# One-hots of a block's cells: two cells side by side instead of four, in rings of four buffers

**Profile.** How to read it: one execution, slowest core, us unless ns; L and a number is a source line. 1 busy time by engine, 2 the same in 40 slices (tenths; PEclk the granted TensorE clock), 3 DMA queues, 4 the chain that set the end, 5 groups by cost and what they waited for, 6 DMA issues and landing times.

```text
span 3824.5 us, 52926 instructions
## 1 busy us (share of the span) xinstructions
PE 3560.0 (93%) x18533; PEld 2890.9 (76%) x18533; DVE 1859.1 (49%) x5619; ACT 1086.6 (28%) x2821; POOL 2183.9 (57%) x2148
## 2 busy tenths in 40 slices
PE   6667999999999999989999999969999999899999
PEld 4644777777777777768888888858888887788887
DVE  7665666666666656644444444323333333323333
ACT  3363444444444444430000000001111011332323
POOL 6506666676676757757777777747777777000000
PEclk9788999999999999999999999989999999999999
DMA  6133666666665666666565555566656565444443
GB/s 194 50 113 117 188 194 188 185 194 190 191 189 183 191 195 190 184 188 182 174 179 178 175 177 178 158 207 179 179 182 181 178 183 151 135 150 171 168 157 112
DMA packets 323653, 655.88 MB, mean 171 GB/s; under 512 B 63162, under 2 KB 186262, under 8 KB 323388
## 3 DMA queue, kind: packets, MB, share of 16 engines
q1 hardware_dynamic: 218732, 369.66, 28.9%
q0 software_dynamic: 102720, 280.94, 26.2%
q10 hardware_dynamic: 1936, 1.84, 0.2%
HBM read 484.19 MB, written 168.01 MB: 171 GB/s over the span
## 4 chain that ended last, share of the span: by engine, by line
PE 77%; DMA 8%; DVE 8%; POOL 3%; issue 2%; ACT 2%; SPq 0%; DVEq 0%; ACTq 0%
PE PS L1688 20%; PE PS L1650 16%; PE PS L1710 13%; PE PS L1611 8%; DMA G<-T,idx 6%; PE PS L1600 5%; PE PS L1588 3%; POOL G L1765 3%; PE PS L1578 2%; PE PS L1479 2%; PE PS L1629 2%; PE PS L1480 2%; DVE soh L1139 1%; PE PS L1456 1%; DMA G<-in_x,srcN 1%
## 5 line engine op out<-in xcount | busy, mean ns | idle before, releaser
L1765 POOL DMA_INDIRECT G<-T,idx x2034 | 2067.4, 1016 | 1002.3 <-PE PS L1688 472.6
L1688 PE MATMUL PS<-G,M 128*128 128x256 f32 (+1 forms) x4068 | 1263.8, 393 | 79.2 <-DMA G<-T,idx 57.6
L1688 PEld LDWEIGHTS PS<-G,M 128*128 128x128 f32 x4068 | 741.7, 196 | 261.8 <-issue 49.7
L1650 PE MATMUL PS<-H,aw 128*128 128x256 f32 x3332 | 913.8, 382 | 6.6 <-DMA aw<-AW 6.6
L1043 DVE TENSOR_SCALAR M<-iot,dlo,wD 128x128 f32<-128x128 f32 x1152 | 414.9, 367 | 728.1 <-PE PS L1688 724.7
L1650 PEld LDWEIGHTS PS<-H,aw 128*128 128x128 f32 x3332 | 625.0, 192 | 84.3 <-issue 7.3
L1710 PE MATMUL PS<-HH,cr 128*128 128x512 f32 x2401 | 549.1, 391 | 10.6 <-DVE cr L1207 10.4
L1710 PEld LDWEIGHTS PS<-HH,cr 128*128 128x128 f32 x2401 | 452.1, 189 | 107.5 <-issue 8.3
L1378 ACT CAST atp<-PS 128x512 bf16<-128x512 f32 (+1 forms) x637 | 362.9, 570 | 424.3 <-PE PS L1600 415.4
L1600 PE MATMUL PS<-soh,doh 128*128 128x256 bf16 x1225 | 420.3, 403 | 3.0 <-DVE OH L1084 2.1
L1611 PE MATMUL PS<-wdoh,soh 128*128 128x128 bf16 x2652 | 360.4, 296 | 0.0
(11 more groups left out here) (218 smaller groups left out, 3089.6 us busy)
## 6 DMA issues: line engine op xcount, KB each, us to landing
aw<-AW SPq DMA_DIRECT2D x238, 448.0 KB, 3.5
AT<-atp SPq DMA_DIRECT2D x588, 128.0 KB
br<-AT SPq DMA_DIRECT2D x84, 896.0 KB, 4.8
AW<-awp SPq DMA_DIRECT2D x204, 256.0 KB
G<-T,idx POOLq DMA_INDIRECT x2034
T<-H SPq DMA_DIRECT2D x96, 128.0 KB
X<-in_x SPq DMA_DIRECT2D x8, 768.0 KB, 14.3
T<-tst SPq DMA_DIRECT2D x48, 128.0 KB, 3.6
```

The costliest lines, as they stand in the source:

```text
L1650: ins = e.matmul(ps, aw[n_ % NAW][:, s_ % 7, :], H[:, s_, :], start=False, stop=s_ == NBK - 1)
L1688: e.matmul(ps, M[m % NM][:, :], G[slot][:, 0:wide_], start=p == 1 and c == 0, stop=c == NC - 1).then_inc(s_mm, 1)
L1765: e.indirect_dma_start(G[slot][:, 0:D], None, TAB[p][0:N, :], bass.IndirectOffsetOnAxis(ap=idx[:, k // NC, k % NC:k % NC + 1], axis=0)).th ...
```

**Starting point.**

| what | value |
|---|---|
| time, median of 3 runs | 3824.72 us (3824.12 to 3834.05) |
| profiled execution: its time, its span | 3826.29 us, 3824.5 us |
| pair matmuls: first and last start | 353.5 and 1683.8 us |
| 700 to 900 us: TensorE busy, VectorE, GpSimd | 195.4, 129.3, 131.8 us of 200; clock 0.99 |
| `doh` written (L1138) | 343 instructions, 138.5 us |
| `soh` written (L1139) | 343 instructions, 221.8 us |
| `wdoh` written (L1142) | 119 instructions |
| VectorE before `doh`, waiting for weigh / pair matmuls | 198.9 / 80.6 us |
| GpSimd before a gather, waiting for nothing shown (640 to 1750 us) | 106.5 us in 350 times |

**Task.**

```python
h = x @ W
norm = deg_inv_sqrt[src] * deg_inv_sqrt[dst]          # layer 2: also * edge_weight
out = segment_sum(h[src] * norm[:, None], dst, num_segments=N)
x = layernorm(x + out)
```

**Change tried.**

`CB`, the cells that stand side by side in one buffer, goes from 4 to 2; the three rings of one-hots go from two buffers to four. A cell's columns are taken from the last axis, so they lie `CB` bf16 values apart. A group of 26 cells becomes 13 batches, where it was 7 (six of 4 cells, one of 2). The filler keeps the memory map the same.

```diff
-CB = 4
+CB, NB = 2, 4
 NBT = (NPOS + CB - 1) // CB
...
-FILL_B, FILL_C = 1456, 600
+FILL_B, FILL_C = 1840, 600
...
-        soh = [sb(f"soh{i}", [P, D, CB], BF16) for i in range(2)]
-        doh = [sb(f"doh{i}", [P, P, CB], BF16) for i in range(2)]
+        soh = [sb(f"soh{i}", [P, D, CB], BF16) for i in range(NB)]
+        doh = [sb(f"doh{i}", [P, P, CB], BF16) for i in range(NB)]
...
-        wdoh = [sb(f"wdoh{i}", [P, 3, P, CB], BF16) for i in range(2)]
+        wdoh = [sb(f"wdoh{i}", [P, 3, P, CB], BF16) for i in range(NB)]
...
-                    if n_ >= 2:
-                        w.wait_ge(s_pc, batch_end(n_ - 2))
...
+                    if n_ >= NB:
+                        before = n_ - NB
+                        w.wait_ge(s_pc, batch_end(before))
...
-                    done(e.tensor_tensor(doh[n_ % 2][:, :, 0:g], irepD[:, :, 0:g], value(1, P), ALU.is_equal), ("doh", n_))
-                    done(e.tensor_tensor(soh[n_ % 2][:, :, 0:g], irepS[:, :, 0:g], value(0, D), ALU.is_equal), ("pairhot", n_))
+                    done(e.tensor_tensor(doh[n_ % NB][:, :, 0:g], irepD[:, :, 0:g], value(1, P), ALU.is_equal), ("doh", n_))
+                    done(e.tensor_tensor(soh[n_ % NB][:, :, 0:g], irepS[:, :, 0:g], value(0, D), ALU.is_equal), ("pairhot", n_))
...
-                    d_, s_ = doh[n_ % 2][:, :, q], soh[n_ % 2][:, :, q]
+                    d_, s_ = doh[n_ % NB][:, :, q], soh[n_ % NB][:, :, q]
...
-                            ins = e.matmul(ps[:, h * P:(h + 1) * P], soh[n_ % 2][:, h * P:(h + 1) * P, q], wdoh[n_ % 2][:, t, :, q],
+                            ins = e.matmul(ps[:, h * P:(h + 1) * P], soh[n_ % NB][:, h * P:(h + 1) * P, q], wdoh[n_ % NB][:, t, :, q],
```

More of the change, by code:

```diff
@@ L1133, in behind_ @@
                     w.wait_ge(s_ce, i + 1)
-                    if n_ >= 2:
-                        w.wait_ge(s_pc, batch_end(n_ - 2))
-                        if BORDER[(n_ - 2) // NBT] >= NB0:
-                            w.wait_ge(s_wg, batch_end(n_ - 2) - NPOS * ((n_ - 2) // NBT - weighed_before((n_ - 2) // NBT)))
-                    done(e.tensor_tensor(doh[n_ % 2][:, :, 0:g], irepD[:, :, 0:g], value(1, P), ALU.is_equal), ("doh", n_))
-                    done(e.tensor_tensor(soh[n_ % 2][:, :, 0:g], irepS[:, :, 0:g], value(0, D), ALU.is_equal), ("pairhot", n_))
+                    if n_ >= NB:
+                        before = n_ - NB
+                        w.wait_ge(s_pc, batch_end(before))
+                        if BORDER[before // NBT] >= NB0:
+                            w.wait_ge(s_wg, batch_end(before) - NPOS * (before // NBT - weighed_before(before // NBT)))
+                    done(e.tensor_tensor(doh[n_ % NB][:, :, 0:g], irepD[:, :, 0:g], value(1, P), ALU.is_equal), ("doh", n_))
+                    done(e.tensor_tensor(soh[n_ % NB][:, :, 0:g], irepS[:, :, 0:g], value(0, D), ALU.is_equal), ("pairhot", n_))
                     if b >= NB0:
                         after(("doh", n_))
-                        done(e.tensor_tensor(wdoh[n_ % 2][:, :, :, 0:g], doh[n_ % 2][:, :, 0:g].unsqueeze(1).to_broadcast([P, 3, P, g]),
+                        done(e.tensor_tensor(wdoh[n_ % NB][:, :, :, 0:g], doh[n_ % NB][:, :, 0:g].unsqueeze(1).to_broadcast([P, 3, P, g]),
                                              clb[j][:, 2:5, j0:j0 + g].unsqueeze(2).to_broadcast([P, 3, P, g]), ALU.mult), ("weighted", n_))
```

**Predicted.** TensorE, about 97% busy, was taken as the bound: pairs 125 and weigh matmuls 53 us free 180 us, GpSimd's gathers cap this at little over 100, VectorE's stalls leave 85 to 90: 3737 us, range 3680 to 3795.

**After the run.** The edit saved 3.6% of the run time.

| what | before | after |
|---|---|---|
| time, median of 4 runs each | 3826.82 us | 3689.38 us (3684.39 to 3693.06) |
| ratio, 95% interval | | 0.9637 (0.9618 to 0.9656) |
| profiled span | 3824.5 us | 3689.8 us |
| first pass: start of its first gather to end of its last | 307.19 to 1701.1 us: 1394 us | 305.42 to 1570.2 us: 1265 us |
| 500 to 1300 us: TensorE, VectorE, GpSimd busy | 776, 523, 547 us of 800 | 703, 606, 630 us of 800 |

The kernel became 137 us faster (between 132 and 146 us by the interval), and 129 us of it lie in the first pass. Lines after the change are one higher from the one-hots of targets on: pairs are L1601, weigh matmuls L1612, gathers L1766.

The account below looks back on a forecast made before the run.

Parts of the forecast that it names:

- Pairs: Dense-block stage beside the first aggregation: pair matmuls fall from 0.22 to 0.12 us, 1274 times, about 125 us.
- Weigh matmuls: Same stage: 0.115 us each, weight load may hold them, so 0.02 us gained each, 2652 times, 53 us.
- The cap by GpSimd: First pass: 882 gathers of 1.09 us plus some 0.30 us between, about 1225 us, leave little over 100 us gain.
- VectorE: the cost: One-hot writes in halves cost VectorE some 105 us more; TensorE stalls more, leaving 85 to 90 us of gain.
- The strongest way to the other side: 4 bytes cost as much as 8; VectorE's 105 us bring stalls and slower gathers, about 3860 us; slower given 0.09.

**Why the prediction was right, and which terms were off.**

The forecast was 3737 us, 87 us faster, and the range of 3680 to 3795 us held the measured 3689.38. The mechanism was right: closer columns free TensorE, and GpSimd's gathers cap what arrives. Two terms were too small, and the effect of a third lay elsewhere, so the measured time came out near the lower end of the range.

**The main cause.** The change halves the time of TensorE's matmuls on one-hots (0.12 us for 0.22 a pair), because a cell's columns lie 4 bytes apart and not 8. With this spacing put into the old kernel alone, its batches of four and its two buffers kept, it took 3683.8 us, the whole gain; with the smaller batches and the four buffers alone, at 8 bytes, it took 3814.95 us against 3830.94 for the kernel before beside it. With columns 16 bytes apart it took 4524.82 us.

**Pairs: right.** The prediction took 0.45 ns a column at 4 bytes from the final product, the 512-column matmuls at the kernel's end: 0.12 us for a pair instead of 0.22. That product has values of 4 bytes side by side and not bf16 values with a gap, so it was a guess that the price carries over. It did: 0.12 us, so 127 us for 1274 pairs.

**Weigh matmuls: too small.** For these, the six products of a cell's sources with its weighted targets, the prediction allowed a gain of 0.02 us each, 53 us, as "their weight load may hold them". They fell from 0.115 to 0.0575 us, which is 153 us for 2652. The load, whose operand is a strided one-hot as well, did not hold them; its recorded duration fell from 116 to 97 ns. The miss did not move the forecast, because the cap below stood at little over 100 us either way.

**The cap by GpSimd: right in kind, the room below it too small.** The prediction put the pass at no less than 882 gathers of 1.09 + 0.30 us, about 1225 us, and so left "little over 100 us" of gain. It subtracted from the wrong length: 1330 us, from the first pair matmul to the last. The gathers begin earlier and end later, and their pass was 1394 us long, so the room was 1394 - 1225 = 169 us. Of this 129 us came, because the gathers became slower, 1.129 us each for 1.084: 882 x 1.129 + 269 us of gaps make 1265 us. This cap is what took half of TensorE's 280 us: with every second gather of the pass left out the changed kernel took 3512.39 us, the kernel before 3786.35, and 274 us came to light.

Why a gather takes longer was not isolated, but the runs narrow it down. A gather took 1084 ns before, 1106 with the smaller batches and four buffers alone, 1107 with the spacing alone, and 1129 with both, so each half of the change cost some 22 ns. It went with VectorE's share of the pass and not with the transfers. With every second gather left out of the changed kernel, transfers ran at 187 GB/s, as before (186), while VectorE was busy for 0.85 of the pass instead of 0.64, and a gather took 1222 ns. With the same cut in the kernel before, transfers ran at 149 GB/s, VectorE was busy for 0.65, and a gather took 1078 ns. No run changed VectorE's share alone, so this stays a correlation.

**VectorE: the cost was right, its effect was not.** Some 105 us more were expected; the three kinds of one-hots together went from about 467 to 571 us. They were to cost 15 to 20 us of the gain through stalls of TensorE. But with the same extra instructions at 8 bytes the kernel was 16 us faster than before, not slower, and in the changed kernel the pair and weigh matmuls waited only 1.4 us for one-hots between 500 and 1300 us. VectorE had time to spare: it waits 8 us for buffers to come free, where it waited 279.5. What the smaller batches may have cost lies in the 22 ns a gather: with the spacing alone the pass took 1248.6 us, 16 us less than with both halves of the change. In the time of the whole kernel the two do not differ clearly (3681.6 to 3686.49 us and 3684.39 to 3693.06).

**The strongest way to the other side** was that 4 bytes cost as much as 8, and VectorE's extra work makes the kernel slower, 3860 us. That it did not hold is shown by the two kernels with one half of the change each (3683.8 and 3814.95 us); the time that it named was too high by about 45 us even for a kernel without the better spacing.

**What to carry to other kernels.**

A matmul's real cost is the step from its start to the next start. Where a bf16 operand is a slice of the last axis, compare that step per column with one whose columns lie closer, and interleave only two slices. The batches can stay as they are: here the layout alone gave the whole gain. Before counting a gain on the busiest engine, sum the next engine's instructions and its fixed gaps over the whole of its own stage, from its first to its last instruction: that is the length that remains. To see how much gain is hidden there, run both kernels with the same piece of the next engine's work taken out.

**What the runs showed of the hardware.**

The time of a 256-column bf16 matmul followed the spacing of its columns: 0.12 us at 4 bytes, 0.22 at 8, 0.44 at 16. At 16 bytes it did not even depend on TensorE's clock: 0.44 us at a granted clock of 1.00 and 0.45 us at 0.50, while an fp32 matmul went from 0.22 to 0.43 us. This points to the reading of the operand, and not the engine's own steps, as what took the time. In the kernel before, 130 columns 36 bytes apart took 0.23 us, where 52 of them took 0.10 us with a stationary operand of the same spacing, so it is the moving columns that count:

```profile
752.10 0.41 PE L1588 MATMUL PS<-OHP,S 128*128 128x130 bf16 x1
...
752.33 0.61 PE L1688 MATMUL PS<-G,M 128*128 128x257 f32 x2
```

That is 1.77 ns a column, about the price at 16 bytes (0.44 us / 256 = 1.72 ns), so at 36 bytes it was no higher than at 16. For each 16 bytes passed over, the steps at 4, 8 and 16 bytes come to nearly the same, 1.9, 1.7 and 1.7 ns. Columns 2 bytes apart gained nothing over 4: in the kernel before, a bf16 matmul over 468 columns side by side started at 803.50 us and the next one at 803.71, which is 0.45 ns a column:

```profile
803.71 1.02 PE L1578 MATMUL PS<-OH,onesb 128*128 128x442 bf16 x5
```

The Trainium skill, "SBUF — State Buffer", section "Door 1: The DMA port swizzle", tells of 16-byte lines that want at least two accesses each, every new line at a price, and infers that one can stride for free up to 8 bf16 values. The end of the growth at 16 bytes agrees with lines of that size; the free stride does not, since 4 values (8 bytes, two accesses to a line) already doubled the time, and only 2 values (4 bytes) ran at the 0.45 ns of columns that lie closest.

A gather's issue on GpSimd hardly depended on how many rows it fetched: 1129 ns for 128 rows, 1079 for 64. And VectorE, too, felt the spacing where it writes: 418 ns for a batch of two cells in `soh` with columns 4 or 8 bytes apart, 631 ns at 16.
